# A Mamba scan inside a vision tower: the product with B on GpSimd, rows of B and C by DMA, decays in PSUM

## The edit

The products with B go to GpSimd and are written straight into one of four tiles `h`, in which the scan and the product with C then work in place. The rows of B and C are stored to DRAM once in a round, and each step reads one row of each back, spread over the 128 partitions by DMA, into two buffers each. The decays are written to PSUM banks 2 and 3, one copy of each. The bf16 split of B and C on VectorE and the spreading products on TensorE go.

```diff
+    h = view(0, TILES, 2, S)                    # TILES = 4
...
+    b_row = sb("b_row", [P, 2, S])
+    c_row = sb("c_row", [P, 2, S])
+    xd = c_row[0:XD, 1, :]
+    bc_dram = nc.dram_tensor("bc_dram", [2 * NS, S], F32, kind="Internal").ap()
...
 # SyncE
+            def load_b(b, k):
+                if k >= 2:
+                    sp.wait_ge(scan_pool.sem, scan_pool.at(b, f"dBu{k - 2}"))
+                sp.dma_start(b_row[:, k % 2, :], bc_dram[k % NS:k % NS + 1, :].to_broadcast([P, S])).then_inc(b_loaded[k % 2], 16)
+            def load_c(b, k):
+                if k >= 2:
+                    sp.wait_ge(scan_vector.sem, scan_vector.at(b, f"hC{k - 2}"))
+                if k == 1:
+                    sp.wait_ge(entry_tensor.sem, entry_tensor.at(b, f"dt{DC - 1}"))
+                row = NS + k % NS
+                sp.dma_start(c_row[:, k % 2, :], bc_dram[row:row + 1, :].to_broadcast([P, S])).then_inc(c_loaded[k % 2], 16)
+            def rnd(b, after, later):
+                sp.wait_ge(entry_scalar.sem, entry_scalar.at(b, "xd"))
+                sp.dma_start(bc_dram, xd[0:2 * NS, :]).then_inc(xd_stored, 16)
+                sp.wait_ge(xd_stored, b * 16 + 16)
+                load_b(b, 0); load_c(b, 0); load_b(b, 1); load_c(b, 1)
+                if after:
+                    load_x(b + 1, 1)
+                for k in range(2, KSTEP + 1):
+                    if k < KSTEP:
+                        load_b(b, k)
+                    if k > 2:
+                        load_c(b, k - 1)
+                    if later and k == 10:
+                        load_x(b + 2, 0)
...
 # GpSimd
+            def input_part(b, k):
+                half = k // NS
+                if k % NS == 0:
+                    pool.wait_ge(entry_vector.sem, entry_vector.at(b, f"du{half}"))
+                if k == 1:
+                    pool.wait_ge(entry_vector.sem, entry_vector.at(b, "delta1"))
+                if k >= TILES:
+                    pool.wait_ge(scan_tensor.sem, scan_tensor.at(b, f"Y{k - TILES}"))
+                pool.wait_ge(b_loaded[k % 2], b * (16 * NS) + 16 * (k // 2 + 1))
+                nc.gpsimd.tensor_tensor(h[:, k % TILES], du[:, 2 * half:2 * half + 2, :], spread_over(b_row[:, k % 2, :], 2), ALU.mult)\
+                    .then_inc(scan_pool.sem, 1)
...
 # ScalarE
             def scan_step(b, k):
                 half, n = divmod(k, NS)
                 if k <= 1:
                     act.wait_ge(entry_vector.sem, entry_vector.at(b, f"delta{k}"))
-                if k >= 2:
-                    act.wait_ge(scan_vector.sem, scan_vector.at(b, f"scan{k - 2}"))
+                if k == 0:
+                    act.wait_ge(entry_scalar.sem, entry_scalar.at(b, "xd"))
                 for i in range(2):
+                    if k:
+                        act.wait_ge(scan_vector.sem, scan_vector.at(b, f"scan{k - 1}_{i}"))
                     c = 2 * half + i
-                    last = A.activation(dA[:, k % 2, i, :], delta[:, c, :], ACT.Exp, scale=a_neg[:, c, n:n + 1])
-                last.then_inc(scan_scalar.sem, 1)
+                    A.activation(ps[:, 2 + i, :], delta[:, c, :], ACT.Exp, scale=a_neg[:, c, n:n + 1]).then_inc(scan_scalar.sem, 1)
...
 # TensorE: spread(2, n) and spread(3, NS + n) of every step go; the sum over the states stays
...
 # VectorE: the bf16 split in entry goes (7 instructions a round)
-            def scan_first(b, k):
...
-                V.tensor_tensor(hs, du[:, 2 * half:2 * half + 2, :], spread_over(ps[:, 2, :], 2), ALU.mult)\
+            def scan(b, k):
+                dve.wait_ge(scan_pool.sem, scan_pool.at(b, f"dBu{k}"))
+                for i in range(2):
+                    dve.wait_ge(scan_scalar.sem, scan_scalar.at(b, f"dA{k}_{i}"))
+                    v = h[:, k % TILES, i, :]
+                    V.tensor_tensor_scan(v, ps[:, 2 + i, :], v, 0.0, ALU.mult, ALU.add).then_inc(scan_vector.sem, 1)
+            def output_part(b, k):
+                dve.wait_ge(scan_vector.sem, scan_vector.at(b, f"scan{k}_1"))
+                dve.wait_ge(c_loaded[k % 2], b * (16 * NS) + 16 * (k // 2 + 1))
+                V.tensor_tensor(h[:, k % TILES], h[:, k % TILES], spread_over(c_row[:, k % 2, :], 2), ALU.mult)\
                     .then_inc(scan_vector.sem, 1)
```

More of the change, by code:

```diff
@@ L27 @@
 KSTEP = 2 * NS
+XD = 2 * NS + 16
+TILES = 4
 MOE = SC + E
@@ L85, in vit_tower @@
             modulated_ffn(nc, three, a, out, hT, means, eps, ps, x_in[:].rearrange("p (a c) s -> p a c s", c=HC), g1_w, g1_b, gate_loaded)
[L88 to L98, removed]
 def mamba_and_experts(nc, ctx, a, hT, ident, means, eps, ps, x_in, qkv_w, o_w, proj_loaded):
@@ L121, in mamba_and_experts @@
     w_out = sb("w_out", [P, DC, H])
-    w_x = sb("w_x", [P, DC, 112])
+    w_x = sb("w_x", [P, DC, XD])
     w_dt = sb("w_dt", [P, DI])
@@ L133, in mamba_and_experts @@
     a_neg = sb("a_neg", [P, DC, NS])
-    pick_state = sb("pick_state", [96, 2 * NS], BF16)
     pick_expert = sb("pick_expert", [P, E], BF16)
-    picks_f = sb("picks_f", [P, 2 * NS + E])
+    picks_f = sb("picks_f", [P, E])
     identb = sb("identb", [P, P], BF16)
@@ L146, in mamba_and_experts @@
     du = sb("du", [P, DC, S])
-    bc = sb("bc", [96, S], BF16)
     mx = sb("mx", [P, HC, S])
@@ L164, in viewer @@
         return view
[L167 to L170, removed]
+    view = viewer(sb("scan_region", [P, TILES * 2 * S]))
+    h = view(0, TILES, 2, S)
     th = view(0, DC, S)
     x_first_hi = view(0, XC // 2, S)
-    thz = view(2048, DC, S)
-    r_bc = view(4096, S)
-    dtl = view(4608, S)
+    thz = view(DC * S, DC, S)
+    b_row = sb("b_row", [P, 2, S])
+    c_row = sb("c_row", [P, 2, S])
+    xd = c_row[0:XD, 1, :]
+    bc_dram = nc.dram_tensor("bc_dram", [2 * NS, S], F32, kind="Internal").ap()
     view = viewer(sb("front_region", [P, 2 * S + DC * (S + TAPS - 1)]))
@@ L204, in mamba_and_experts @@
     setup_vector = Steps(sem("setup_vector"), [f"tok{k}" for k in range(XC)]
-                         + ["tap", "tapb", "cap", "aneg", "identb", "pick_state", "pick_expert", "pad"])
+                         + ["tap", "tapb", "cap", "aneg", "identb", "pick_expert", "pad"])
     setup_scalar = Steps(sem("setup_scalar"), ["aexp"])
@@ L212, in mamba_and_experts @@
     entry_tensor = Steps(sem("entry_tensor"), ["bcdt"] + [f"dt{c}" for c in range(DC)])
-    entry_scalar = Steps(sem("entry_scalar"), ["thu", "thz", "dtl"] + [f"abs{c}" for c in range(DC)] + ["exp", "ln0", "ln1"])
-    entry_vector = Steps(sem("entry_vector"), ["u", "bc1", "r1", "bc2", "r2", "bc3"] + [f"pos{c}" for c in range(DC)]
+    b_loaded, c_loaded = ([sem(f"{n}_loaded{i}") for i in range(2)] for n in ("b", "c"))
+    xd_stored = sem("xd_stored")
+    entry_scalar = Steps(sem("entry_scalar"), ["thu", "thz", "xd"] + [f"abs{c}" for c in range(DC)] + ["exp", "ln0", "ln1"])
+    entry_vector = Steps(sem("entry_vector"), ["u"] + [f"pos{c}" for c in range(DC)]
                          + ["zg", "delta0", "du0", "delta1", "du1"])
-    scan_tensor = Steps(sem("scan_tensor"), [f"{name}{at}" for k in range(-1, KSTEP + 1) for name, at in tensor_scan_parts(k)]
-                        + ["proj"])
-    scan_scalar = Steps(sem("scan_scalar"), [f"dA{k}" for k in range(KSTEP)])
+    scan_tensor = Steps(sem("scan_tensor"), [f"Y{k}" for k in range(KSTEP)] + ["proj"])
+    scan_scalar = Steps(sem("scan_scalar"), [f"dA{k}_{i}" for k in range(KSTEP) for i in range(2)])
+    scan_pool = Steps(sem("scan_pool"), [f"dBu{k}" for k in range(KSTEP)])
     scan_vector = Steps(sem("scan_vector"), [n for k in range(KSTEP) for n in
-                                             [f"dBu{k}", f"scan{k}"] + (["skip0", "gated0"] if k == NS else []) + [f"hC{k}"]]
+                                             [f"scan{k}_0", f"scan{k}_1"] + (["skip0", "gated0"] if k == NS else []) + [f"hC{k}"]]
                         + ["skip1", "gated1", "res"])
@@ L253, in load_x @@
             def load_x(b, hi):
-                if hi and b:
+                first = isinstance(b, int) and b == 0
+                if hi and not first:
                     sp.wait_ge(front_tensor.sem, front_tensor.at(b, "tok_lo"))
-                elif b:
+                elif not first:
                     sp.wait_ge(front_tensor.sem, front_tensor.at(b - 1, "tok"))
-                sp.dma_start(x_tile(b, hi), a["x"][b][:, hi * half:(hi + 1) * half, :]).then_inc(x_loaded[hi], 16)
+                src = a["x"][b] if isinstance(b, int) else a["x"][bass.ds(b, 1)].rearrange("n p c s -> (n p) c s")
+                sp.dma_start(x_tile(b, hi), src[:, hi * half:(hi + 1) * half, :]).then_inc(x_loaded[hi], 16)
             for dst, src in (
@@ L274, in _ @@
                 (w_x[:], a["w_x"].rearrange("(c p) o -> p c o", p=P)),
-                (w_dt[96:112, :], a["w_dt"]),
+                (w_dt[2 * NS:XD, :], a["w_dt"]),
                 (w_out[:], a["w_out"].rearrange("(c p) o -> p c o", p=P)),
@@ L285, in _ @@
                 sp.dma_start(dst, src).then_inc(experts_loaded, 16)
```

(71 more changed lines are left out.)

## The program it belongs to

```python
def _mamba(x, W_in, conv_w, conv_b, W_xproj, W_dt, b_dt, A_log, D_skip, W_out):   # x: [8, 512, 256]
    ...                                         # u: [8, 512, 512] after the convolution, z: the gate
    x_dbl = jnp.einsum('bld,de->ble', u, W_xproj)
    dt_lr = x_dbl[..., :DT_RANK]                              # 16
    Bm = x_dbl[..., DT_RANK:DT_RANK + D_STATE]                # 16
    Cm = x_dbl[..., DT_RANK + D_STATE:]                       # 16
    delta = jax.nn.softplus(jnp.einsum('blr,rd->bld', dt_lr, W_dt) + b_dt)
    A = -jnp.exp(A_log)
    dA = jnp.exp(jnp.einsum('bld,dn->bldn', delta, A))
    dBu = (delta * u)[..., None] * Bm[:, :, None, :]

    def step(h, inp):
        dA_t, dBu_t, C_t = inp
        h = dA_t * h + dBu_t
        y_t = jnp.einsum('bdn,bn->bd', h, C_t)
        return (h, y_t)
    ...
    y = (y + D_skip * u) * jax.nn.silu(z)
    return jnp.einsum('bld,de->ble', y, W_out)

h = tok(x)                      # sums over the token tensor
h = h + mamba(layernorm(h))     # this is where the change acts
h = h + experts(layernorm(h))   # 16 routed experts (top 4) and a shared one
h = h + attention(layernorm(h))
h = h + modulated_ffn(layernorm(h))
```

## Baseline

| what | before |
|---|---|
| time, median of 3 runs | 2834.29 us (2832.68 to 2837.3) |
| profiled execution, span | 2833.3 us |
| VectorE (DVE) busy | 2183.7 us, 77% of the span |
| TensorE (PE) busy | 2471.3 us, 87% |
| ScalarE (ACT) busy | 810.4 us, 29% |
| GpSimd (POOL) busy | 45.7 us, 2% |
| DVE, PE busy in 500 to 750 us | 231.61 and 221.39 of 250 us |
| mean granted TensorE clock | 0.942 |

### Its profile

The page is one execution under the profiler, slowest core; times in us unless marked ns, Lnnn a source line. Parts: engine busy times, 40 slices in busy tenths (PEclk is TensorE's granted clock), DMA queues, the critical chain, the costliest instruction groups (busy, mean ns, idle before and its releaser), DMA issues. The chain is left out here.

```text
span 2833.3 us, 20673 instructions
## 1 busy us (share of the span) xinstructions
PE 2471.3 (87%) x6116; PEld 1071.5 (38%) x6116; DVE 2183.7 (77%) x2352; ACT 810.4 (29%) x1138; POOL 45.7 (2%) x32
## 2 busy tenths in 40 slices
PE   6776899889988988988998896798899999798999
PEld 2322433433343333333334332234344444343443
DVE  2898999899899989989989998995445999753000
ACT  2432432432342243243233323231132000120121
POOL 0000000000000000000000000000000000320000
PEclk8888899999999989999999997998999999999999
DMA  4000000000000000000000000000100000448231
GB/s 160 30 0 0 30 1 0 30 0 0 15 15 0 0 30 0 0 20 11 0 6 24 0 0 0 0 0 0 38 0 1 0 0 0 175 165 317 77 108 52
DMA packets 30190, 92.71 MB, mean 33 GB/s; under 512 B 6096, under 2 KB 17160, under 8 KB 23200
## 3 DMA queue, kind: packets, MB, share of 16 engines
q1 hardware_dynamic: 25264, 65.67, 6.8%
q10 hardware_dynamic: 2304, 16.78, 1.4%
q0 software_dynamic: 2544, 9.44, 0.9%
HBM read 67.76 MB, written 24.12 MB: 32 GB/s over the span
## 5 line engine op out<-in xcount | busy, mean ns | idle before, releaser
L719 DVE TENSOR_TENSOR_SCAN scan_region<-scan_region 128x512 f32<-128x512 f32 x512 | 599.0, 1211 | 13.8 <-ACT scan_region L366 0.9
L427 PE MATMUL ps<-scan_region,ident 128*128 128x512 f32 x1024 | 535.7, 649 | 3.0 <-DVE scan_region L727 3.0
L366 ACT ACTIVATE scan_region<-delta,a_neg 128x512 f32<-128x512 f32 x512 | 340.8, 713 | 618.8 <-DVE scan_region L719 617.8
L427 PE MATMUL ps<-bc,pick_state 96*128 96x512 bf16 x512 | 207.6, 409 | 166.6 <-DVE scan_region L727 152.5
L714 DVE TENSOR_TENSOR scan_region<-du,ps 128x1024 f32<-128x1024 f32 x256 | 312.3, 1220 | 27.9 <-PE ps L427 15.8
L727 DVE TENSOR_TENSOR scan_region<-scan_region,ps 128x1024 f32<-128x1024 f32 x256 | 311.1, 1215 | 12.2 <-DVE route_region L817 3.6
L427 PEld LDWEIGHTS ps<-scan_region,ident 128*128 128x128 f32 x1024 | 214.7, 210 | 182.6 <-issue 159.2
L427 PE MATMUL ps<-mx,up_w 128*128 128x512 f32 x512 | 252.0, 615 | 11.5 <-DVE m_act L747 11.5
L427 PE MATMUL ps<-m_act,down_w 128*128 128x512 f32 x512 | 239.6, 592 | 0.3 <-DVE m_act L752 0.3
L427 PEld LDWEIGHTS ps<-bc,pick_state 96*128 96x128 bf16 x512 | 53.1, 104 | 382.8 <-DVE scan_region L727 265.2
L387 ACT ACTIVATE m_act<-ps 128x512 f32<-128x512 f32 x160 | 95.4, 596 | 310.0 <-PE ps L427 310.0
(11 more groups left out here) (206 smaller groups left out, 2624.3 us busy)
## 6 DMA issues: line engine op xcount, KB each, us to landing
tw<-in_tw_dram SPq DMA_DIRECT2D x16, 1024.0 KB, 12.7
own_w<-mixed ACTq DMA_DIRECT2D x16, 1024.0 KB, 8.2
tw<-own_w SPq DMA_DIRECT2D x16, 1024.0 KB, 7.3
x_in<-in_x_dram SPq DMA_DIRECT2D x15, 1024.0 KB, 5.0
out_dram<-x_in POOLq DMA_DIRECT2D x8, 512.0 KB, 7.7
part_w<-base_part POOLq DMA_DIRECT2D x6, 512.0 KB, 6.6
w_base<-part_w SPq DMA_DIRECT2D x48, 64.0 KB, 4.4
up_w<-in_up_dram SPq DMA_DIRECT2D x1, 2048.0 KB, 10.5
```

Source lines behind the costliest of these rows:

```text
L366: last = A.activation(dA[:, k % 2, i, :], delta[:, c, :], ACT.Exp, scale=a_neg[:, c, n:n + 1])
L427: return nc.tensor.matmul(o, w, x, start=first, stop=last)
L719: last = V.tensor_tensor_scan(hs[:, i, :], dA[:, k % 2, i, :], hs[:, i, :], 0.0, ALU.mult, ALU.add)
```

## Expected

VectorE was taken to set the pace where the change acts. Steps gaining -142, expert steps +25, routing +23, round start +10 and collisions +20 summed to -64 us: 2770 us, range 2670 to 2860 us.

## Measured

Slower: a run takes 3.0% more time than it did.

The changed kernel takes 2921.03 us (median of 4 runs, 2912.59 to 2928.9) against 2834.97 us before: a ratio of 1.0305, 95% interval 1.0289 to 1.032. It is slower by 3%, about 86 us. The profiled execution's span is 2917.4 us.

A forecast was written before the change was run, and what follows sets the result against it.

The forecast's parts named there:

- I allow 20 us for collisions: Product with C, reading two SBUF tiles while GpSimd reads and writes SBUF: collisions cost +20 us over the kernel.
- The rival named for slower: In each of 256 steps VectorE and GpSimd hold each other up 0.7 us, 179 us, giving 2929 us; slower had chance 0.22.
- the waits for ScalarE: VectorE waits about 1.4 us in each of 140 expert steps (net +25 us); two routing steps of seven rounds, +23 us.
- what was set down for the start of a round: At round start, the first GpSimd product stands between du and scan; less the removed split of B and C, +10 us.
- ScalarE's order: In 140 expert steps the tanh comes behind a decay awaiting the scan; each loses 0.18 us instead of gaining 1.22, +25 us.
- the work removed: In 256 scan steps the product with B, 1.22 us each, leaves VectorE: 312 us at most; 116 steps gain fully, -142 us.
- If the tanh were ready all the same, the time would be near 2600 us: Faster case for the expert steps: VectorE doesn't wait for ScalarE's tanh, and the kernel takes near 2600 us.

## Looking back

### Why the prediction was wrong

The prediction was 2770 us (2670 to 2860), faster; the kernel took 2921.03 us, slower by 3.05% (interval 2.89% to 3.20%).

**The main cause, and the step that failed: "I allow 20 us for collisions".** The change makes the product with C read two SBUF tiles, and beside it GpSimd now reads SBUF for the product with B. The forecast set down 20 us for that with no row behind them. The two shut each other out: the product with C rose from 1.215 to 1.791 us (147 us in 256 steps), the convolution from 0.744 to 1.287 us (52 us), and du and the routing comparisons, which read SBUF alone as well, by about 50 us. That is about 250 us where 20 us were set down: the term alone was some 230 us too small, and the whole forecast 151 us. Shown: with one wait added so that GpSimd's product ran beside the scans, which have their decays in PSUM, all these lengths went back (1.221 and 0.748 us), VectorE was busy 247 us less, and the kernel took 2674.03 us, 247 us less. And with the decays moved back from PSUM to SBUF in a kernel timed like that (with ScalarE's program turned round as told below, and with three tiles `h` instead of four), the scans were the ones held up, 2.221 us for 1.205 us, and the time rose from 2558.97 to 3023.43 us.

The Trainium skill states this in "SBUF — State Buffer", section "Who interferes with whom": a VectorE instruction with two SBUF inputs contends with a GpSimd instruction that reads SBUF, and the second to start blocks until the first is done. The traces agree, in both directions: 2.42 us for a product of 1.21 us begun under a GpSimd product, and 3.20 us for a GpSimd product of 2.35 us begun under such a scan.

The rival named for slower had this mechanism: VectorE and GpSimd hold each other up, 0.7 us or 179 us in all, and the time is 2929 us. That this lies within 8 us of the measured time is partly luck: the longer instructions cost 247 us, about 1 us in each step, and two other terms came out smaller than forecast, the waits for ScalarE by 51 us and what was set down for the start of a round, less the split of B and C, by about 29 us. What the forecast didn't ask is beside which instruction GpSimd's product would start. Nothing in the change ties it to the scans: it starts when a row of B has landed (839 of its 1332 us of waiting end so), and that was often after the scans: 98 of the 256 products with C and 42 of the 96 convolution steps began under a GpSimd product.

**What held: ScalarE's order.** The forecast was that with one copy of the decays the expert's activation, a tanh on ScalarE that VectorE needs next, comes behind a decay that waits for the scan, so that VectorE stands still for about 1.4 us in each of 140 steps, 196 us, and 23 us more in the routing steps. The wait measured 1.27 us in the timeline; over the kernel VectorE's wait for the tanh rose from 60.8 to 206.1 us, 145 us, and its waits at two routing steps rose from 4.7 to 21.4 and from 3.9 to 10.2 us, 23 us as forecast. The mechanism was right; the waits in the expert steps measured a quarter less than forecast. Shown: the decays' wait alone, put into the kernel before, cost 200 us (3032.59 us), and with the tanh ahead of the decays in ScalarE's program the changed kernel took 2719.02 us.

**What held: the work removed.** VectorE lost 312.3 us of products with B, as forecast, and 26.4 us of the split of B and C, which the forecast had netted into a loss of 10 us for the start of a round. In VectorE's ledger: 339 us removed, 247 us of longer instructions and 176 us of idle time added (145 for the tanh, 23 in routing, 8 elsewhere), together 84 us, the difference of the two spans.

**The time without either loss.** "If the tanh were ready all the same, the time would be near 2600 us" assumed few collisions; with the tanh ahead of the decays and the wait that places GpSimd's product beside the scans, the kernel took 2532.11 us, 10.6% below the kernel before. So the change with these two edits is worth about 300 us. Neither edit takes away work; both losses came from when things start.

### What to carry to other kernels

Before an elementwise product goes to GpSimd, list what VectorE will run beside it: here an instruction with both factors in SBUF lost up to a whole GpSimd product (2.35 us), a scan with a factor in PSUM lost nothing, and a single wait that places GpSimd's work beside the latter was worth 247 us. Before a buffer loses its second copy, read what else stands behind its writer in that engine's program: a wait that is harmless for the buffer can delay an unrelated instruction that the bottleneck needs. In a page, an untouched instruction whose mean rises without a wait (the convolution, 744 to 1287 ns) points to something shared with another engine; how often the two meet is then a matter of the schedule.

### What the runs showed of the hardware that was not expected

A short instruction is held up as long as a long one: a routing product of 64 elements in each partition, both factors in SBUF, took 1577 ns in the mean in the changed kernel and 225 ns before. Five of its eight runs began under a GpSimd product and took 2.3 to 2.4 us, the other three 224 ns. A reduction, with one input, kept its 686 ns, also in the six of 16 cases that began under a GpSimd product. But one input isn't always enough: a `TENSOR_SCALAR` of 16 elements, with one tensor input, took 174 ns seven times and 2228 ns the one time it began under a GpSimd product. GpSimd's product of 1024 elements took 2.35 us by itself, not the 2.07 us that half of the 2048-element row gave. The groups by line of the kernel after, and the routing product before (L807):

```profile
L814 DVE TENSOR_TENSOR route_region<-sc,route_region 128x64 f32<-128x64 f32 x8 | 12.6, 1577 | 0.3
...
L824 DVE TENSOR_REDUCE route_region<-route_region 128x32 f32<-128x512 f32 x16 | 11.0, 686 | 0.5
...
L813 DVE TENSOR_SCALAR route_region<-route_region 128x16 f32<-128x16 f32 x8 | 3.4, 431 | 0.3
```

```profile
L807 DVE TENSOR_TENSOR route_region<-sc,route_region 128x64 f32<-128x64 f32 x8 | 1.8, 225 | 0.3
```
